# Quantised feed-forward: row scales applied before fp32 transposes and products, one clip, and the padded buffer filled by ScalarE

### Which function is being tuned?

```python
def act_quant(x):
    scale = 127.0 / jnp.clip(jnp.max(jnp.abs(x), axis=-1, keepdims=True), 1e-05)
    return jnp.clip(jnp.round(x * scale), -128, 127) / scale

def weight_quant(w):
    scale = 1.0 / jnp.clip(jnp.mean(jnp.abs(w)), 1e-05)
    return jnp.clip(jnp.round(w * scale), -1, 1) / scale

h = bit_linear(layernorm(x), w1)      # act_quant(x) @ weight_quant(w1).T, 128 -> 512
h = depthwise_conv1d(h, conv_w, conv_b)   # 3 taps along the 56 positions
h = silu(h)
x = x + tanh(g_ffn[1]) * bit_linear(h, w2)    # 512 -> 128, quantised in the same way
```

### Which lines change?

The rows of the first quantisation stay in fp32. After rounding they are clipped with MAGIC still added, in one pass, and a second pass subtracts MAGIC and multiplies each row by its full scale (row and weight). They are transposed in fp32 and multiplied in fp32 with the ternary weights, which stay in fp32 too. The diagonal, its product with ones and the row of scales go away; the first product already has its scale, and ScalarE copies it from PSUM into the padded buffer, two chunks at a time, in place of VectorE, which multiplied it one chunk at a time. The hidden rows are clipped in one pass with MAGIC still added, transposed in fp32, and ScalarE subtracts MAGIC as it moves them from PSUM into the bf16 buffer. 1/127 is folded into the maximum, which drops one small step in each quantisation of a half.

```diff
@@ -105,9 +105,8 @@
         pick = sb("pick", [E, E], f32r)
         den1 = sb("den1", [128, 2, 3])
         magic = sb("magic", [128, 1])
+        minus_magic = sb("minus_magic", [128, 1])
         wsc = sb("wsc", [128, 8])
-        ident_bf = sb("ident_bf", [128, 128], bf16)
-        fw1_q = sb("fw1_q", [128, F], bf16)
         fw2_q = sb("fw2_q", [128, F], bf16)
 
 
@@ -169,10 +168,6 @@
         bank = [ps_all[:, i, :] for i in range(4)] + [p[:, :] for p in ps]
         SBANK, OBANK, MBANK = 4, 6, 7
 
-        bank_bf = [b.bitcast(bf16) for b in bank]
-        xq_view = ctx_nat[0:TT, 0, 0:NTT * D // 2].bitcast(bf16).rearrange("p (k d) -> p k d", k=NTT)
-        xqT_view = ctx_nat[:, 0, 512:512 + NTOK // 2].bitcast(bf16)
-        hq_view = ctx_T[0:TT, 0, 0:NTT * F // 2].bitcast(bf16)
         hqT_view = ctx_T[:, 1, 0:FC * NTOK // 2].bitcast(bf16)
         hq_f32 = w1_sb[0:TT, FC * NB * SP1:FC * NB * SP1 + NTT * F].rearrange("p (k f) -> p k f", k=NTT)
 
@@ -801,33 +796,22 @@
 
             def xq_transposes(hf):
                 pe.wait_ge(sem("xq_done"), hf + 1)
-                pe.wait_ge(sem("ident_bf"), 1)
                 for i in range(HT):
-                    last = tp(bank_bf[HALF_BANKS[hf][0]][:, TT * i:TT * i + TT], xq_view[:, HT * hf + i, :], ident_bf[0:TT, 0:TT])
+                    last = tp(bank[HALF_BANKS[hf][0]][:, TT * i:TT * i + TT], xn[:, HT * hf + i, :], ident[0:TT, 0:TT])
                 last.then_inc(sem("xq_tp"), 1)
-
-            def spread_scales(hf):
-
-                pe.wait_ge(sem("xs_diag"), hf + 1)
-                pe.wait_ge(sem("ones"), 1)
-                for i in range(HT):
-                    last = mm(bank[HALF_BANKS[hf][1]][:, TT * i:TT * i + TT], ones[0:TT, :], xn[:, HT * hf + i, 0:TT],
-                              start=True, stop=True)
-                last.then_inc(sem("xs_mm"), 1)
 
             def hidden_products(hf):
                 pe.wait_ge(sem("xq_T"), hf + 1)
-                pe.wait_ge(sem("xs_row"), hf + 1)
                 pe.wait_ge(sem("fw1_q"), 1)
                 for c in range(FC):
-                    last = mm(bank[HALF_BANKS[hf][c // 2]][:, HN * (c % 2):HN * (c % 2) + HN], fw1_q[:, 128 * c:128 * c + 128],
-                              xqT_view[:, HN * hf:HN * hf + HN], start=True, stop=True)
+                    last = mm(bank[HALF_BANKS[hf][c // 2]][:, HN * (c % 2):HN * (c % 2) + HN], la("fw1")[:, 128 * c:128 * c + 128],
+                              x_T[:, HN * hf:HN * hf + HN], start=True, stop=True)
                     if c % 2:
                         last.then_inc(sem("h1_mm"), 1)
 
             def hidden_to_tokens(hf):
                 pe.wait_ge(sem("silu_done"), FC * (hf + 1))
-                pe.wait_ge(sem("h1_read"), FC * (hf + 1))
+                pe.wait_ge(sem("h1_read"), FC // 2 * (hf + 1))
                 for i in range(HT):
                     k = HT * hf + i
                     for c in range(FC):
@@ -840,8 +824,8 @@
                     k = HT * hf + i
                     pe.wait_ge(sem("hq_done"), k + 1)
                     for c in range(FC):
-                        last = tp(bank_bf[HALF_BANKS[hf][i]][:, TT * c:TT * c + TT], hq_view[:, F * k + 128 * c:F * k + 128 * c + 128],
-                                  ident_bf[0:TT, 0:TT])
+                        last = tp(bank[HALF_BANKS[hf][i]][:, TT * c:TT * c + TT], hq_f32[:, k, 128 * c:128 * c + 128],
+                                  ident[0:TT, 0:TT])
                     last.then_inc(sem("hq_tp"), 1)
 
             def output_products(hf):
@@ -888,14 +872,12 @@
                     half_to_tokens(0)
             xq_transposes(0)
             transpose_c(NB // 2 - 1)
-            spread_scales(0)
             output_projection(1)
             hidden_products(0)
             half_to_tokens(1)
             keep_warm(30, bank[2])
             hidden_to_tokens(0)
             xq_transposes(1)
-            spread_scales(1)
             hidden_products(1)
             keep_warm(24, bank[2])
             hidden_to_tokens(1)
@@ -1085,11 +1067,7 @@
 
             def evac_xq(hf):
                 act.wait_ge(sem("xq_tp"), hf + 1)
-                A(xqT_view[:, HN * hf:HN * hf + HN], bank_bf[HALF_BANKS[hf][0]][:, 0:HN], ACT.Copy).then_inc(sem("xq_T"), 1)
-
-            def evac_scales(hf):
-                act.wait_ge(sem("xs_mm"), hf + 1)
-                A(x_T[:, HN * hf:HN * hf + HN], bank[HALF_BANKS[hf][1]][:, 0:HN], ACT.Copy).then_inc(sem("xs_row"), 1)
+                A(x_T[:, HN * hf:HN * hf + HN], bank[HALF_BANKS[hf][0]][:, 0:HN], ACT.Copy).then_inc(sem("xq_T"), 1)
 
             def taps_and_silu(hf):
                 def silu(c):
@@ -1097,9 +1075,15 @@
                     at = NTOK * c + HN * hf
                     A(hid[1][:, at:at + HN], hid[0][:, at:at + HN], ACT.Silu).then_inc(sem("silu_done"), 1)
 
+                act.wait_ge(sem("conv_edges"), 1)
+                for i in range(FC // 2):
+                    act.wait_ge(sem("h1_mm"), FC // 2 * hf + i + 1)
+                    A(hconv[:, 2 * i:2 * i + 2, HB * hf:HB * hf + HB, 1:1 + SQ],
+                      bank[HALF_BANKS[hf][i]][:, 0:2 * HN].rearrange("p (c b s) -> p c b s", c=2, b=HB), ACT.Copy)\
+                        .then_inc(sem("h1_read"), 1)
                 for c in range(FC):
 
-                    act.wait_ge(sem("h1_read"), FC * hf + c + 1)
+                    act.wait_ge(sem("h1_read"), FC // 2 * hf + c // 2 + 1)
                     A(hid[0][:, NTOK * c + HN * hf:NTOK * c + HN * hf + HN].rearrange("p (b s) -> p b s", b=HB),
                       hconv[:, c, HB * hf:HB * hf + HB, 0:SQ], ACT.Identity,
                       scale=la("convw")[:, 3 * c:3 * c + 1], bias=la("convb")[:, c:c + 1]).then_inc(sem("tap0"), 1)
@@ -1120,7 +1104,8 @@
                 for i in range(HT):
                     k = HT * hf + i
                     act.wait_ge(sem("hq_tp"), k + 1)
-                    A(hqT_view[:, FC * TT * k:FC * TT * (k + 1)], bank_bf[HALF_BANKS[hf][i]][:, 0:FC * TT], ACT.Copy).then_inc(sem("hq_T"), 1)
+                    A(hqT_view[:, FC * TT * k:FC * TT * (k + 1)], bank[HALF_BANKS[hf][i]][:, 0:FC * TT], ACT.Identity, bias=minus_magic[:, :])\
+                        .then_inc(sem("hq_T"), 1)
 
             act.wait_ge(sem("s1_mm"), 1)
             evac_ctx(18, 21)
@@ -1141,11 +1126,9 @@
                     half_y(0)
             evac_xq(0)
             evac_c(NB // 2 - 1)
-            evac_scales(0)
             half_y(1)
             taps_and_silu(0)
             evac_xq(1)
-            evac_scales(1)
             round_hidden(0)
             taps_and_silu(1)
             evac_hq(0)
@@ -1370,7 +1353,6 @@
                 for i, name in enumerate(("fw1", "fw2")):
                     V.tensor_reduce(wsc[:, i:i + 1], la(name), AX.X, ALU.add, apply_absolute_value=True)\
                         .then_inc(sem("w_abs"), 1)
-                V.tensor_copy(ident_bf[:, :], ident).then_inc(sem("ident_bf"), 1)
                 dve.wait_ge(sem("w_sum"), 1)
                 link(V.tensor_scalar(wsc[:, 4:6], bank[5][:, 0:2], 1.0 / (D * F), 1e-5, ALU.mult, ALU.max))
                 V.reciprocal(wsc[:, 6:8], wsc[:, 4:6]).then_inc(sem("w_scale"), 1)
@@ -1418,37 +1400,21 @@
 
                 k0, k1 = HT * hf, HT * hf + HT
                 link(V.tensor_reduce(half_rows(5, hf), xn[:, k0:k1, :], AX.X, ALU.max, apply_absolute_value=True))
-                link(V.tensor_scalar(half_rows(5, hf), half_rows(5, hf), 1e-5, None, ALU.max))
+                link(V.tensor_scalar(half_rows(5, hf), half_rows(5, hf), 1e-5, 1.0 / 127.0, ALU.max, ALU.mult))
                 link(V.reciprocal(half_rows(6, hf), half_rows(5, hf)))
-                link(V.tensor_scalar(half_rows(6, hf), half_rows(6, hf), 127.0, None, ALU.mult))
                 for k in tiles(hf):
                     last = V.tensor_scalar(xn[:, k, :], xn[:, k, :], small[:, 6, k:k + 1], MAGIC, ALU.mult, ALU.add)
+                V.tensor_scalar(half_rows(7, hf), half_rows(5, hf), wsc[0:TT, 4:5], None, ALU.mult)
                 link(last)
                 xf = xn[:, k0:k1, :].rearrange("p k d -> p (k d)")
-                link(V.tensor_scalar(xf, xf, MAGIC, 127.0, ALU.subtract, ALU.min))
-                V.tensor_scalar(xq_view[:, k0:k1, :].rearrange("p k d -> p (k d)"), xf, -128.0, None, ALU.max)\
-                    .then_inc(sem("xq_done"), 1)
-
-            def diagonal_scales(hf):
-
-                dve.wait_ge(sem("xq_done"), hf + 1)
-                link(V.tensor_scalar(half_rows(7, hf), half_rows(5, hf), wsc[0:TT, 4:5], 1.0 / 127.0, ALU.mult, ALU.mult))
+                link(V.tensor_scalar(xf, xf, MAGIC + 127.0, MAGIC - 128.0, ALU.min, ALU.max))
                 for k in tiles(hf):
-                    last = V.tensor_scalar(xn[:, k, 0:TT], ident[0:TT, 0:TT], small[:, 7, k:k + 1], None, ALU.mult)
-                last.then_inc(sem("xs_diag"), 1)
```

(28 more changed lines are left out.)

### What does the profiler show before the change?

How to read it: one execution, slowest core, us unless ns; L and a number is a source line. 1 busy time by engine, 2 the same in 40 slices (tenths; PEclk the granted TensorE clock), 3 DMA queues, 4 the chain that set the end, 5 groups by cost and what they waited for, 6 DMA issues and landing times.

```text
span 350.3 us, 8402 instructions
## 1 busy us (share of the span) xinstructions
PE 321.3 (92%) x3382; PEld 257.6 (74%) x3382; DVE 239.6 (68%) x460; ACT 215.3 (61%) x337; POOL 125.0 (36%) x132
## 2 busy tenths in 40 slices
PE   8797999999999999999999988999989779998883
PEld 8466878888887887888877778678767636577782
DVE  6688757757858677588596554579998534336895
ACT  3545677568666775686656477977776454362563
POOL 6898547249353262362200370045650200000000
PEclk9999999999999999999999999999999999998996
DMA  8199937957759489397592946600000000000001
GB/s 239 47 220 234 239 107 145 248 149 176 179 146 229 100 194 225 91 210 175 139 211 63 305 114 173 181 0 3 0 0 2 0 0 2 3 0 3 0 2 26
DMA packets 15242, 40.10 MB, mean 114 GB/s; under 512 B 3978, under 2 KB 8202, under 8 KB 15204
## 3 DMA queue, kind: packets, MB, share of 16 engines
q1 hardware_dynamic: 13588, 35.16, 40.8%
q0 software_dynamic: 1328, 4.00, 4.9%
q10 hardware_dynamic: 288, 0.41, 0.4%
HBM read 18.13 MB, written 0.23 MB: 52 GB/s over the span
## 4 chain that ended last, share of the span: by engine, by line
PE 66%; DVE 21%; ACT 6%; issue 4%; POOL 2%; DVEq 0%; ACTq 0%; POOLq 0%
PE bank L422 11%; PE bank L499 10%; PE banks L475 9%; DVE rowmax L1250 8%; PE bank L409 5%; PE bank L398 4%; PE banks L767 3%; PE bank L882 2%; PE bank L722 2%; ACT probs L990 2%; PE bank L403 1%; PE bank L723 1%; PE bank L724 1%; PE banks L700 1%; PE bank L430 1%
## 5 line engine op out<-in xcount | busy, mean ns | idle before, releaser
L1250 DVE TENSOR_REDUCE rowmax<-bank 128x1 f32<-128x500 f32 x168 | 108.7, 675 | 26.0 <-PE bank L499 24.2
L990 ACT ACTIVATE probs<-banks 125x896 f32<-125x896 f32 x96 | 85.0, 917 | 34.7 <-PE bank L422 21.4
L499 PE MATMUL bank<-k_hi,qd_hi 128*128 128x500 f32 x168 | 69.6, 451 | 5.2 <-DVE rowmax L1250 1.9
L475 PE MATMUL banks<-q_st,k_st 97*125 97x224 f32 x384 | 59.3, 283 | 1.9 <-ACT probs L990 1.0
L475 PEld LDWEIGHTS banks<-q_st,k_st 97*125 97x125 f32 x384 | 52.5, 188 | 9.6 <-ACT probs L990 4.3
L499 PEld LDWEIGHTS bank<-k_hi,qd_hi 128*128 128x128 f32 x168 | 29.6, 189 | 18.4 <-DVE rowmax L1250 11.4
L422 PE MATMUL bank<-probs,v_aug 125*18 125x112 f32 x1536 | 41.5, 260 | 1.0 <-ACT probs L990 1.0
L422 PEld LDWEIGHTS bank<-probs,v_aug 125*18 125x18 f32 x1536 | 35.4, 98 | 8.7 <-ACT probs L990 5.8
L1584 POOL CAST k_hi<-k_f 128x500 fp32r<-128x500 f32 x21 | 12.6, 600 | 71.7 <-ACT k_f L922 66.7
L1647 POOL TENSOR_TENSOR w_lo<-w_sb,w_hi 128x512 fp32r<-128x512 f32 x16 | 22.6, 1424 | 28.9 <-DVE w_hi L1281 28.5
L1571 POOL TENSOR_TENSOR k_lo<-k_f,k_hi 128x500 fp32r<-128x500 f32 x24 | 30.0, 1253 | 4.2 <-ACT k_f L922 1.1
(11 more groups left out here) (257 smaller groups left out, 571.9 us busy)
## 6 DMA issues: line engine op xcount, KB each, us to landing
k_st<-k_hi SPq DMA_DIRECT2D x64, 187.5 KB, 5.4
ctx_nat<-ctx_in SPq DMA_DIRECT2D x9, 672.0 KB
k_st<-k_lo SPq DMA_DIRECT2D x28, 187.5 KB, 6.0
ctx<-ctx_in SPq DMA_DIRECT2D x6, 672.0 KB
w_sb<-w_in POOLq DMA_DIRECT2D x4, 512.0 KB, 7.8
q_st<-qd_hi SPq DMA_DIRECT2D x64, 28.0 KB, 2.2
late<-late_in POOLq DMA_DIRECT2D x1, 861.5 KB, 9.4
q_st<-qd_lo SPq DMA_DIRECT2D x28, 28.0 KB, 2.5
```

The source lines that it names most:

```text
L475: last = mm(bank[2 * (t % 2) + g // 2][0:KT, GC * (g % 2):GC * (g % 2) + GC], k_st[par][0:97, g, KT * t:KT * t + KT], q_st[0:97, par, GC * ...
L499: mm(bank[row_bank(b, u)][:, 0:CH], qd_hi[:, o, 128 * c:128 * c + 128], k_hi[:, o, CH * m:CH * m + CH], start=True, stop=True).then_inc(se ...
L990: A(probs[0:KT, (NT * b + t) % RING, :].rearrange("p (a c) -> p a c", a=2), ps_all[0:KT, 2 * (t % 2):2 * (t % 2) + 2, 0:2 * GC], ACT.Exp). ...
L1250: V.tensor_reduce(rowmax[:, NCH * c + m:NCH * c + m + 1], bank[row_bank(b, u)][:, 0:CH], AX.X, ALU.max)\
```

### How long did it take before?

| what | value |
|---|---|
| time, median of 3 runs | 352.05 us (351.9 to 355.36) |
| the profiled execution: its own time, and its span | 352.53 us, 350.3 us |
| busy over the span | TensorE 321.3 us (92%), VectorE 239.6 (68%), ScalarE 215.3 (61%), GpSimd 125.0 (36%) |
| chain that ended last, whole span | TensorE 66%, VectorE 21%, ScalarE 6% |
| chain from 300 us on, costliest lines | PE L882 11.2%, PE L767 4.9%, ACT L1103 4.8%, DVE L1463 4.7%, DVE L1456 4.5%, ACT L1116 4.4%, DVE L1455 4.2%, DVE L1476 3.4%, DVE L1475 2.9% |
| one small VectorE step on the chain (L1421, L1422, L1423) | 0.18 us, and 0.02 us to the next |
| clip of two tiles of xn: L1428, then L1429 | 0.30 us, then 0.31 us |
| diagonal of a half: L1435, then L1437 x2 | 0.24 us, then 0.46 us |
| scaling two tiles of xn by a row factor, L1425 x2 | 0.49 us |
| clip of one hidden tile: L1475, then L1476 | 0.35 us, then 0.43 us |
| transposes of a hidden tile in bf16, the last four (L843) | 0.57 us |
| ScalarE on 128x448 fp32, mean of 32 (L1050, earlier stage) | 630 ns |
| fp32 product over 224 tokens on the chain (L792, one product, two records) | 0.39 us |
| granted TensorE clock, 319 to 320, 320 to 321, 321 to 324 us | 1.00, 0.90, 0.50 |
| fourth tile: product read and added (L1481) ends | 347.88 us (starts 347.53) |

### Did it help?

New time over old: 0.994, so faster.

The changed kernel takes 351.22 us (median of 12 runs, 349.85 to 353.76); in the same rounds the kernel before took 353.01 us (12 runs). The ratio is 0.994, with a 95% interval of 0.9915 to 0.9965: 1.8 us less by the medians. Every ratio leaves out the few runs that were over 1.5% slower than the fastest of their kernel, the medians do not, so a ratio need not be the quotient of the two medians beside it. The profiled execution took 350.3 us, with a span of 348.4 us. VectorE was busy for 234.0 us in place of 239.6, ScalarE for 216.7 in place of 215.3.

What follows compares the result with a forecast made beforehand. Only the last stage changes, a chain of short steps between VectorE, ScalarE and TensorE, with TensorE's fixed list and ScalarE's order able to limit gains. Terms summed to 0.9 to 1.0 us gained: 351.1 us, range 349.3 to 352.4.

Steps and rivals of the forecast that it cites:

- The first half's quantisation comes out even: First half, quantising up to its first consumer: 0.2 us less for the dropped small step, about 0.2 more for the scaling pass.
- fp32 products delay the attention's transposes by 0.6 us: First half: four products go from 0.78 us to 1.5 to 2.5, so the second half's attention transposes end about 0.6 later.
- The first convolution ends 0.8 us earlier: First half: VectorE saves 1.25 us of products with scales and gets through the first convolution 0.8 us earlier.
- 0.7 us for the diagonal of the second half: VectorE no longer makes the 0.7 us diagonal and has the first hidden maxima some 1.4 us sooner.
- The warming products end later: First half: the 8.10 us of warming products ahead of the transposes back to tokens start later and so end later.
- ScalarE rounding and filling in turn takes the lead from 1.4 us at the first maxima to 0.5 at the second half's first tap: Second half: ScalarE rounds, then makes two fills of about 0.6 us; the time gained so far falls to about 0.5 us.
- One clip in place of two and the dropped step raise the lead to 1.3 us by the second half's scales: Second half: one clip frees VectorE for the second maxima, the dropped step adds 0.2 us; time gained reaches 1.3 us.
- Of the two last clips one pass of 0.4 us counts: End of the second half: the two last clips save 0.4 us each, of which one counts.
- The last transposes meet the low clock, and 0.45 us are given back in all: End of the stage: fp32 transposes at granted clock 0.50 give back about 0.4 us, the evacuation 0.05.
- The way to the other side: Low clock through the first half's fp32 and warming products pushes the transposes to tokens back over 2 us: 353.0 us.

### Why the time fell by 1.8 us, and the prediction's sum was half of it

**The main cause** is the shorter chain of steps from engine to engine in the quantised feed-forward, above all VectorE's part of it. Two things were taken off it: the diagonal of scales, and VectorE's pass over the first products (1.25 us in each half), in whose place ScalarE copies them. Counted from one common event just ahead of the stage (the start of VectorE's write of `c_nat`), the stage took 34.49 us before, in a profile with the full clock, and 32.63 after: 1.86 us less. VectorE was done with the first convolution 1.10 us earlier (15.68 and 14.58 us) and began the first hidden maxima 1.86 us earlier (19.19 and 17.33 us). With everything changed but the copies put on VectorE, still at full clock up to there, the first convolution ended at 16.39 us and the first maxima came at 19.1. So without the move to ScalarE the first half gains next to nothing: the longer fp32 products and VectorE's own, later copies take back what the diagonal gives.

With the first quantisation's changes alone, and the hidden rows clipped and transposed as before, the kernel took 351.34 us against 353.61; with the hidden rows' changes alone 353.39, no difference that the runs resolve. With everything changed but the copies on VectorE it took 354.38 us against 353.66, no faster than before, but its profile also had a clock of 0.50 from 333 to 339 us.

**The clock** moves the time by 1.3 us in the kernel before, where the chain moves it by 1.9. With warming products (products of ones that only keep TensorE busy) in TensorE's waits, the kernel before went from 353.66 to 352.39 us, ratio 0.9964. The changed kernel took 350.07 us with such products and 351.22 without, in different jobs; its ratios to the kernel before, 0.9917 and 0.994, have intervals that overlap, so its own loss, 0.8 to 1.2 us, is not resolved. With warming products in both, the change is worth 2.3 us by the medians and 1.7 by the ratios, on both sides of the chain's 1.86. In the kernel with the hidden rows' changes alone, the clock fell to 0.50 after TensorE had worked for 0.27 us in 1.8 us. This agrees with what the Trainium skill says in "TensorE: Matmul & The Clock Gate" (Part 1): a gate passes part of the clock's pulses by how busy TensorE has recently been. The section also says that the same kernel meets the switch at different places from run to run; the changed kernel's own runs had mean clocks from 0.983 to 0.996, with 353.76 us at the lowest and 349.9 to 350.7 us at 0.996.

The change also altered how much the clock falls. The kernel before never had a mean above 0.990 in the 54 runs whose clock was read; the changed one had 0.991 or more in 10 of 12. The profiles suggest why, though no run isolates it. Behind the first half's transposes to tokens, TensorE waits with little work for the second half's first products. In the old order this stretch is 3.2 us long at full clock; in the two profiles that came to it at full clock with nothing added there, the clock fell within it. With seven warming products in it the clock held. With ScalarE's copies and no diagonal it is 1.4 us long, with fp32 products as with bf16, and the clock held in all four profiles. With the copies on VectorE it is 2.3 us, and the clock fell.

Point by point:

- **The time** of 351.1 us was forecast and 351.22 measured, but from a gain of 0.9 to 1.0 us on a kernel taken at 352.05 us. Timed beside the changed kernel, that one took 353.01 us, so the gain was 1.8 us. That the number came so close is luck: the kernel before was taken about 1 us too fast and the gain about 0.9 us too small.
- **The first half's quantisation comes out even**: right. It ends 5.67 us after the common event in both.
- **fp32 products delay the attention's transposes by 0.6 us**: 0.08 us in the two profiles, because the clock fell there before and not after; 0.42 us at equal clocks (8.92 against 9.34 us).
- **The first convolution ends 0.8 us earlier**: mis-sized; 1.43 us in the profiles, 1.10 at equal clocks. The prediction took VectorE to be the limit. The chain runs through ScalarE: its copies start when the products end, and the two first taps and then the 1.28 us load of its table follow, 1.43 us earlier than before (1.10 at equal clocks). The Trainium skill's "ScalarE: Activation LUTs" (What ACT_TABLE_LOAD costs) has about 1283 ns for the load itself, and the trace agrees; the drain of about 1380 ns that the section adds does not show here, as the next activation starts 0.01 us after the load ends.
- **0.7 us for the diagonal of the second half**: right, 0.76 us (from the end of the first convolution to the first maxima, 3.51 against 2.75 us).
- **The warming products end later**: not in the profiled pair, where they took 6.86 us in place of 8.10 at the kept clock; at equal clocks they end 0.42 us later (16.00 against 15.58 us after the common event). In neither kernel does VectorE wait for what stands behind them in the first half.
- **ScalarE rounding and filling in turn takes the lead from 1.4 us at the first maxima to 0.5 at the second half's first tap**: near in the loss, wrong in the lead. At equal clocks it went from 1.86 to 1.13 us: the dropped small step added 0.20, and ScalarE's two copies took 0.93.
- **One clip in place of two and the dropped step raise the lead to 1.3 us by the second half's scales**: the rise was forecast at 0.8 us and was 0.54, from 1.13 to 1.67 us (30.01 and 28.34 us after the event), because after the change VectorE waits 0.49 us for TensorE's transposes ahead of the second maxima. ScalarE's evacuations of hidden rows then held the last rounding and took 0.14 us, where the forecast's sum leaves 0.25 to 0.35.
- **Of the two last clips one pass of 0.4 us counts**: mis-sized. From the start of the last rounding to the last clip's end went 2.57 us before and 1.91 after, so 0.66 us counted: before, both tiles' clips had stood end to end on VectorE.
- **The last transposes meet the low clock, and 0.45 us are given back in all**: the clock held to 345 us, and the fp32 transposes and evacuation gave back 0.33 us at equal clocks (2.20 us from the last clip to the end, against 1.87).
- **The way to the other side**, a low clock through the first half that costs over 2 us, was not met at that place. Its kind is real in the second half: with the copies on VectorE the clock fell at about 332 us, the products took 1.6 us longer and the warming products behind them 1.3 us longer, VectorE waited 2.09 us for the transposes behind those, and the kernel was no faster than before.

What stays open: whether the hidden rows' part adds to the time beside the first part. The traces give it about 1 us of chain at equal clocks (the stage takes 34.0 us without it, of which 0.42 are the low clock, against 32.63), the medians 0.1 us, with intervals of a quarter per cent to each side. Nor do the runs say how much of the 1.8 us between the medians is chain and how much is a clock that falls less often.

### What carries over to other kernels?

In a tail of short dependent steps, count the chain through every engine that a value passes, a table load and fixed fillers among them: removing work from one engine pays only as far as the next one's list lets it. Where an engine's clock follows its own activity, a step moved on another engine also moves that engine's waits, so compare two versions at equal granted clock before pricing a step. The cheapest test is to fill the waits with harmless work in both versions and time again.

### What did the runs show of the hardware that was not expected?

- Where the clock falls is worth more than that it falls: at 321 us it cost 0.34 us of chain in the kernel before. Near 332 us it stretched 24 warming products from 5.5 to 7.4 us and brought them onto the chain, and the stage took 36.12 us against 34.49 with the clock kept.
- Filling one wait of TensorE need not help: with eleven added products the clock held at 321 us and dropped at 332, and the time stayed (ratio 0.9989). Only with seven more in the second half did the kernel before get faster (0.9964). The same fall at 332 us was met with nothing added, so that the filling moved it is not shown.
- A low clock early can spare a fall later: in the profile of before it delayed the first half's transposes, TensorE's stretch of little work behind them was 2.8 us, against 3.2 in the kernel before with the clock kept, and the clock held through it. This is one profile, and no run tests it.
- The fp32 products do not protect the clock. With bf16 in their place the mean clocks were 0.989 to 0.995, the kernel took 350.21 us against 353.66, and the four products 0.40 us on the chain in place of 1.53.
